# Four graph layers on one core: where stores are issued and awaited, and what stands beside the norms

## The chip, the core and the metric

The kernel runs on one core of a Trainium2 chip. Its engines are TensorE (PE, weight loads PEld), VectorE (DVE), ScalarE (ACT), GpSimd (POOL) and SyncE (SP). SP, ACT and POOL issue transfers; POOL's go through a software queue (q0), those of SP and ACT through hardware queues (q1, q10). The metric is the device time of one execution in microseconds.

## What is computed

A node table `x` (3125 x 64) goes through four layers. Each normalises the rows, clamps them at zero and adds a message-passing layer over 53125 edges:

```python
h = jnp.maximum(_layernorm(x, axis=-1), 0.0)
x = x + _L0_gnn_ref(edge_index, edge_type_64, h, L0_gnn_relation_emb, L0_gnn_W)
h = jnp.maximum(_layernorm(x, axis=-1), 0.0)
x = x + _L1_gnn_ref(h, edge_attr_8, edge_attr_64, edge_weight, ...)
h = jnp.maximum(_layernorm(x, axis=-1), 0.0)
x = x + _L2_gnn_ref(h, edge_index, edge_weight, ...)
h = jnp.maximum(_layernorm(x, axis=-1), 0.0)
x = x + _L3_gnn_ref(h, edge_index, ...)
```

Layer 1 builds each edge's key from the source row times eight edge harmonics (`edge_sh`), and weighs it by a small network of the edge's 64 features:

```python
tp = (x_src[:, :, None] * edge_sh[:, None, :]).reshape(n_edges, d * s)
out1 = jnp.concatenate([x_src, tp], axis=-1)
out2 = _mlp(edge_inv, W1, W2, W3)
return out1 * out2
```

## The kernel before

The program is a chain of blocks. In a block each engine runs its own written-out list; at its end all five engines meet in a barrier, and behind each layer `renew()` (two more barriers, with the semaphores cleared between them) follows. Nothing overlaps across a block's end, except a transfer that nobody waits for. Nodes lie as 128 partitions x 25 blocks x 64 features; edges, padded and sorted, as 440 tiles of 128, taken in 110 groups of four.

`prepare` sorts the edges and ends with `harmonic_rows`. There ScalarE squares the harmonics (`hrsq`), TensorE turns them, ScalarE casts the result to bf16 (part 0 of `hrrows`), and VectorE makes the two remainders (parts 1 and 2), in seven rounds of four quads. SP then stores `hrrows` to `sh2` in memory (the profile writes `sh`), four groups of partitions times three parts, each store 32 partitions x 28 quads x 128 bf16 (256 bytes in a piece), and waits for all twelve:

```python
sp.wait_ge(s_v, 3 * (QUADS // 4))
for g in range(4):
    for j in range(3):
        sp.dma_start(out[g, 8 * j:8 * (j + 1)].rearrange("s t q e -> (s t) q e"),
                     rows[32 * g:32 * (g + 1), j, :, :]).then_inc(s_o, 16)
sp.wait_ge(s_o, 16 * 12)
```

`layer0` begins with the block `l0_start`: SP loads the weights of layer 0 and, early, the key networks of layer 1 (`K.s`, `K.w`, `K3`, the wide `l0K3f`); VectorE prepares small tables, waits for all ten loads of the latter (`s_k`), copies `l0K3f` into `K3` and makes the norm (`layernorm_relu`). Then `layer0_tables` writes the gather table, and `layer0_logits` runs the long loop over the edges: POOL gathers rows of the table, ScalarE loads harmonic rows from `sh2`, and keys for layer 1 are made by the way.

`layer1` and `layer3` begin with a block of loads by SP (`l1_start` with ten, `l3_start` with seven) that waits for their landing; in layer 3 VectorE also adds two bias rows there. Then `norm_and_table` makes the norm `h` and SP stores it to `c.rows` and waits for the landing. Then `split3`, a block of its own, cuts `h` into three bf16 parts in four steps on VectorE. Then the loop over edges starts: SP loads `loc`, POOL gathers from `c.rows`. Layer 3 ends with `layer3_output`.

Of the kernel before, what the change touches and what calls it, by code (L numbers as in the profile page):

```python
# [26 lines left out]
P = 128  # L27
# [4 lines left out]
U = 4  # L32
# [77 lines left out]
def split3(nc, c, name, x):  # L110

    parts = c.sb(name + "parts", [P, BLOCKS, 3, D], BF16, c.layer)
    s_v = c.sem(name + "v")
    with nc.sbuf_tensor(name + "rest", [P, BLOCKS, D], F32) as rest, nc.Block(name) as block:  # L114
        @block.vector
        def _(dve):
            V = nc.vector
            v = Chain(dve, s_v)
            v.link(V.tensor_copy(parts[:, :, 0, :], x[:]))
            v.link(V.tensor_tensor(rest[:], x[:], parts[:, :, 0, :], ALU.subtract))  # L120
            v.link(V.tensor_copy(parts[:, :, 1, :], rest[:]))
            v.link(V.tensor_tensor(parts[:, :, 2, :], rest[:], parts[:, :, 1, :], ALU.subtract))
    return parts
# [15 lines left out]
def program(nc, a, out):  # L139
    with ExitStack() as ctx:  # L140
# [20 lines left out]
        c.s_apart = nc.alloc_semaphore("apart")  # L161
        c.iota = sb("iota", [P, P])
# [224 lines left out]
def layer0(nc, c):  # L387
# [4 lines left out]
    with st:  # L392
# [16 lines left out]
        with ExitStack() as once:  # L409
# [9 lines left out]
            def _(sp):  # L419
# [12 lines left out]
            def _(dve):  # L432
# [3 lines left out]
                def root(ins):  # L436
# [6 lines left out]
                                       bc(c.iota[0:PARTS, 0:8].unsqueeze(2), [PARTS, 8, D]), turnF[:, 0:1], None, ALU.is_equal))  # L443
                dve.wait_ge(s_k, 16 * 10)
# [116 lines left out]
def layer0_logits(nc, c, name, G, L, T1, typ, W1, W2, K3, pick, u, hop):  # L561
# [6 lines left out]
    with ExitStack() as st:  # L568
# [28 lines left out]
        def _(pool):  # L597
            for g in range(GROUPS):
# [41 lines left out]
        def _(act):  # L640
# [50 lines left out]
            edges(0)  # L691
            harmonics(0)
# [119 lines left out]
def norm_and_table(nc, c, name, h, t, scale=None, width=D):  # L812
# [3 lines left out]
    with nc.Block(name) as block:  # L816
        @block.vector
        def _(dve):
# [7 lines left out]
            if scale is not None:  # L826
                v.link(V.tensor_tensor(h[:], h[:], bc(scale[:].unsqueeze(2), [P, BLOCKS, D]), ALU.mult))
            V.tensor_copy(c.tick[:], c.ones[:, 0:1]).then_inc(s_h, 1)

# [213 lines left out]
def layer3(nc, c):  # L1043
# [4 lines left out]
    with st:  # L1048
# [6 lines left out]
        s_in = sem("l3_in"); s_v = sem("l3_v")  # L1055
        with nc.Block("l3_start") as block:
            @block.sync
            def _(sp):
                sp.dma_start(src[:], c.src_dram).then_inc(s_in, 16)
                for i, k in enumerate(("self", "neigh", "var")):  # L1060
                    sp.dma_start(Wt[i][:], a[f"l3_WT_{k}"]).then_inc(s_in, 16)
                    sp.dma_start(row[:, i, :], a[f"l3_b_{k}"].partition_broadcast(P)).then_inc(s_in, 16)
                sp.wait_ge(s_in, 16 * 7)

            @block.vector
            def _(dve):
                v = Chain(dve, s_v)
                dve.wait_ge(s_in, 16 * 7)
                for i in (1, 2):
                    v.link(nc.vector.tensor_tensor(row[:, 0, :], row[:, 0, :], row[:, i, :], ALU.add))  # L1070
        norm_and_table(nc, c, "l3n", h, t)
        with ExitStack() as c.layer:
            parts = split3(nc, c, "l3p", h)
            layer3_edges(nc, c, src, parts, acc)
# [3 lines left out]
def layer3_output(nc, c, h, acc, t, Wt, row):  # L1078
# [6 lines left out]
    with ExitStack() as st:  # L1085
# [242 lines left out]
def layer1(nc, c):  # L1328
# [6 lines left out]
    with st:  # L1335
# [7 lines left out]
        with nc.Block("l1_start") as block:  # L1343
            @block.sync
            def _(sp):
                sp.dma_start(src[:], c.src_dram).then_inc(s_in, 16)
                sp.dma_start(val[:].rearrange("p s f -> p (s f)"), c.val_dram).then_inc(s_in, 16)
                sp.wait_ge(s_w2, 1)
                for b in range(2):
                    for t_ in range(2):  # L1350
                        sp.dma_start(Wl[b * D:(b + 1) * D, t_, b * HEADS:(b + 1) * HEADS],
                                     a["l1_W_logit"][t_ * D:(t_ + 1) * D, :]).then_inc(s_in, 16)
                for b in range(2):
# [1154 lines left out]
```

## Time and profile before

| | us |
|---|---|
| Three runs | 5087.27, 5053.72, 5050.82 |
| Their median | 5053.72 |
| Profiled execution: time | 5079.86 |
| Its span, first to last instruction | 5078.1 |

Engines' busy shares of the span: PE 68%, DVE 63%, POOL 56%, ACT 24%. A busy share is a mean over stages with different limits. In a row of the timeline the first two numbers are the start and the length in us; the bracket at the end is the idle time of that engine just before, and what ended it. `SPq` is a transfer that SP issues: its length is the time of issuing, not of the transfer. `PEq` as a releaser here mostly means a barrier.

### The profile page before, as it was taken

How to read it: one execution, taken by the hardware profiler on the slowest of the kernel's cores; microseconds unless marked ns; L12 is line 12 of the kernel's file. 1: busy time of each engine (PE TensorE's matmuls, PEld its weight loads, DVE VectorE, ACT ScalarE, POOL GpSimd, SP SyncE). 2: the span in 40 equal slices, each digit the busy share in tenths (PEclk: the TensorE clock that was granted, in tenths of full speed). 3: DMA queues.
4: the chain of work that ended last, by engine and by line, in shares of the span. 5: the costliest groups of instructions: out<-in, count | busy, mean ns of one | idle time of the engine just before them, and what ended most of it. 6: DMA issues, size and time to landing. Idle time of an engine off the chain costs nothing. (4 is left out here: it accounts for less than half of the span.)

```text
span 5078.1 us, 95820 instructions
## 1 busy us (share of the span) xinstructions
PE 3456.0 (68%) x19475; PEld 2269.2 (45%) x19476; DVE 3210.3 (63%) x8051; ACT 1229.7 (24%) x4334; POOL 2868.7 (56%) x3304
## 2 busy tenths in 40 slices
PE   0343331799988699997556664788888896655656
PEld 0233331344436444445545553455555572345555
DVE  8977774566657566666722224888888831266665
ACT  0000001233221122221100000677777720011111
POOL 0277770577750277771067774688888810067774
PEclk9999999988879788888855555899999967858686
DMA  0233222567660144442044443111111107422222
GB/s 23 27 58 56 55 49 57 149 206 204 200 164 0 47 131 131 130 129 31 20 122 128 126 128 72 28 33 32 33 33 33 34 4 325 184 54 52 52 52 34
DMA packets 498132, 434.79 MB, mean 86 GB/s; under 512 B 241256, under 2 KB 415110, under 8 KB 492806
## 3 DMA queue, kind: packets, MB, share of 16 engines
q1 hardware_dynamic: 268294, 269.10, 18.0%
q0 software_dynamic: 83712, 87.75, 9.2%
q10 hardware_dynamic: 146048, 77.07, 5.7%
q8 instruction: 28, 0.46, 0.0%
q14 instruction: 50, 0.41, 0.0%
HBM read 321.46 MB, written 112.11 MB: 85 GB/s over the span
## 5 line engine op out<-in xcount | busy, mean ns | idle before, releaser
L1202 POOL DMA_INDIRECT l3aY<-rows,l3src x440 | 424.2, 964 | 511.9 <-POOLq L114 378.2
L1634 ACT ACTIVATE l1vxs<-l1vxa,l1val 128x64 f32<-128x64 f32 x2640 | 649.1, 395 | 226.3 <-POOL l1vxa L1597 221.9
L604 POOL DMA_INDIRECT l0a1R<-table,recS x440 | 424.8, 965 | 348.9 <-POOLq L506 201.1
L1425 POOL DMA_INDIRECT l1aR<-rows,l1src x440 | 415.9, 945 | 360.2 <-POOLq L114 208.5
L1975 POOL DMA_INDIRECT recS_dram<-rbuf,idx x416 | 418.1, 1005 | 355.9 <-DVE idx L2136 239.0
L604 POOL DMA_INDIRECT l0a0R<-table,recS x440 | 426.2, 969 | 259.1 <-issue 130.6
L1609 POOL DMA_INDIRECT adj<-l1vent,l1ventI x440 | 440.8, 1002 | 121.9 <-issue 120.2
L1720 PE MATMUL l1vps_s<-l1vY,l1vH 128*128 128x291 f32 x1760 | 494.2, 423 | 0.7 <-DVE l1acc L1668 0.7
L1303 PE MATMUL l3aps_s<-l3aY,l3aH 128*128 128x193 f32 x880 | 259.8, 460 | 229.0 <-DVE l3aY L1241 229.0
L2200 PE MATMUL ps_sel<-C,HT 128*128 128x25 f32 x832 | 198.0, 391 | 310.4 <-DVE Cc L2105 310.4
L1720 PEld LDWEIGHTS l1vps_s<-l1vY,l1vH 128*128 128x128 f32 x1760 | 317.6, 190 | 161.2 <-issue 84.1
L1733 PE MATMUL l1vps_d<-l1V,l1vg 64*128 64x288 f32 x1760 | 274.1, 430 | 137.7 <-DVE l1vY L1677 137.6
L1668 DVE TENSOR_TENSOR l1acc<-l1acc,l1vps_s 128x582 f32 x440 | 331.9, 754 | 34.6 <-PE l1vps_s L1720 3.5
L1677 DVE TENSOR_TENSOR l1vY<-l1vps_d,l1vxs 128x576 f32<-128x576 f32 x440 | 312.5, 749 | 36.9 <-DVE l1acc L1668 28.8
L2200 PEld LDWEIGHTS ps_sel<-C,HT 128*128 128x128 f32 x832 | 185.4, 328 | 320.9 <-DVE Cc L2105 320.9
L1303 PEld LDWEIGHTS l3aps_s<-l3aY,l3aH 128*128 128x128 f32 x880 | 214.2, 270 | 241.9 <-DVE l3aH L1267 183.7
L1487 DVE TENSOR_TENSOR l1az<-l1aps_q,l1aR 128x256 f32<-128x256 f32 x110 | 46.7, 424 | 417.7 <-DMA l1aR<-rows,l1src 211.4
L1733 PEld LDWEIGHTS l1vps_d<-l1V,l1vg 64*128 64x128 f32 x1760 | 152.0, 186 | 252.9 <-DVE l1vY L1677 230.1
L1541 PEld LDWEIGHTS l1aps_l<-l1Wl,l1ascT 128*128 128x128 f32 x880 | 195.8, 328 | 33.6 <-DVE l1ascT L1493 33.6
L1532 PE MATMUL l1aps_z<-ident,l1az 128*128 128x128 f32 x220 | 75.8, 448 | 193.8 <-DVE l1az L1487 193.8
L1541 PE MATMUL l1aps_l<-l1Wl,l1ascT 128*128 128x8 f32 x880 | 206.2, 364 | 0.0
L2250 ACT ACT_TABLE_LOAD x1 | 1.3, 1283 | 786.6 <-PEq L2205 786.6
(570 smaller groups left out, 7367.6 us busy)
## 6 DMA issues: line engine op xcount, KB each, us to landing
l2A<-adj SPq DMA_DIRECT2D x39, 1600.0 KB, 14.6
adj<-zeros SPq DMA_DIRECT2D x55, 732.0 KB
l1akk<-keys SPq DMA_DIRECT2D x110, 256.0 KB
row<-in_src_by_tile SPq DMA_DIRECT2D x106, 256.0 KB
l0a0loc<-locS_dram SPq DMA_DIRECT2D x111, 128.0 KB
l0a1loc<-locS_dram SPq DMA_DIRECT2D x111, 128.0 KB
l1aloc<-loc_dram SPq DMA_DIRECT2D x111, 128.0 KB
l3aloc<-loc_dram SPq DMA_DIRECT2D x111, 128.0 KB
```

The source lines that it names most:

```text
L604: nc.gpsimd.indirect_dma_start(out=R[y][:, k, :], out_offset=None, in_=c.table, in_offset=bass.IndirectOffsetOnAxis(ap=c.recS[:, g * U + k ...
L1202: nc.gpsimd.indirect_dma_start(out=Y[y][:, k, D:2 * D], out_offset=None, in_=c.rows_flat, in_offset=bass.IndirectOffsetOnAxis(ap=src[:, g ...
L1303: last = T.matmul(ps_s[h][k // 2][:, k % 2, :], H[h][:, k, :], Y[y][:, k, :], start=True, stop=True)
L1425: nc.gpsimd.indirect_dma_start(out=R[h][:, k, :], out_offset=None, in_=c.rows_flat, in_offset=bass.IndirectOffsetOnAxis(ap=src[:, g * U + ...
L1541: last = T.matmul(ps_l[h][:, 2 * j:2 * (j + 1), :], scT[h][:, t_, j * P:(j + 1) * P], Wl[:, t_, :], start=(t_ == 0), stop=(t_ == 1))
L1609: nc.gpsimd.indirect_dma_start(out=c.adj, out_offset=bass.IndirectOffsetOnAxis(ap=entI[h][:, k:k + 1], axis=0), in_=ent[h][:, k:k + 1], in ...
L1634: last = A_.activation(view[:, s, :], xa[h][:, k, :], ACT.Copy, scale=val[:, ds(at + k, 1), 1 + s:2 + s].rearrange("p a f -> p (a f)"))
L1668: V.tensor_tensor(d, d, ps_s[j], ALU.add).then_inc(s_acc, 1)
L1720: last = T.matmul(ps_s[k % 2][:, j, :], H[h][:, k, :], Y[h][:, k, j * HALF_M:(j + 1) * HALF_M], start=True, stop=True)
L1733: last = T.matmul(ps_d[b][:, j, :], g2[h][b * D:(b + 1) * D, k // 2, :], V3[b * D:(b + 1) * D, j * HALF_F:(j + 1) * HALF_F], start=True, s ...
L1975: last = nc.gpsimd.indirect_dma_start(out=c.recS_dram, out_offset=bass.IndirectOffsetOnAxis(ap=idx[h][:, k:k + 1], axis=0), in_=rbuf[h][:, ...
L2200: last = T.matmul(ps_sel[h][:, k, :], HT[h][:, k * P:(k + 1) * P], C[:, h, k, :], start=True, stop=True)
```

## The change

Three things move. The twelve stores of `harmonic_rows` are issued by three engines: SP issues the four of part 0 as soon as ScalarE's last cast is done, and one of part 2; ScalarE issues three of part 2; POOL issues the four of part 1. The block no longer waits for their landing: POOL waits for it before its first gather of layer 0, ScalarE before its first load of harmonic rows; the two semaphores for this are not cleared by `renew()`. In `l0_start` four loads go from SP to ScalarE, and the wait for the loads with the two copies into `K3` goes behind the norm. In layers 1 and 3 the blocks of loads go away: SP issues the loads at the head of `norm_and_table`'s block, and waits for them at its end; the four steps of the split follow the norm in the same block, beside the store of `h`, and use the norm's scratch tile for the remainder. The addition of layer 3's bias rows goes to the head of `layer3_output`.

```diff
@@ split3: steps in the caller's block in place of a block of its own
-def split3(nc, c, name, x):
-    parts = c.sb(name + "parts", [P, BLOCKS, 3, D], BF16, c.layer)
...
+def split3(V, v, x, parts, rest):
+    v.link(V.tensor_copy(parts[:, :, 0, :], x[:]))
+    v.link(V.tensor_tensor(rest[:], x[:], parts[:, :, 0, :], ALU.subtract))
+    v.link(V.tensor_copy(parts[:, :, 1, :], rest[:]))
+    v.link(V.tensor_tensor(parts[:, :, 2, :], rest[:], parts[:, :, 1, :], ALU.subtract))
@@ layer0, l0_start
 sp:
-                    sp.dma_start(K.w[D:P, b * D:(b + 1) * D], a["l1_Wv2"]).then_inc(s_k, 16)
-                    sp.dma_start(K3[b * D:(b + 1) * D, 4, :], a["l1_Wk3"][:, 0:D]).then_inc(s_k, 16)
 act:
+                for b in range(2):
+                    act.dma_start(K.w[D:P, b * D:(b + 1) * D], a["l1_Wv2"]).then_inc(s_k, 16)
+                    act.dma_start(K3[b * D:(b + 1) * D, 4, :], a["l1_Wk3"][:, 0:D]).then_inc(s_k, 16)
 dve:
+                v.link(V.tensor_copy(typ[:], c.recS[:, 0:STEPS, 2]))
+                layernorm_relu(v, V, root, c.x, emb, t)
+                v.link(V.tensor_copy(res[:], emb[:]))
                 dve.wait_ge(s_k, 16 * 10)
                 for b in range(2):
                     v.link(V.tensor_copy(K3[b * D:(b + 1) * D, 0:4, :],
                                          wide[b * D:(b + 1) * D, :].rearrange("p (d c t) -> p t c d", c=4, t=2)[:, b, :, :]))
-                v.link(V.tensor_copy(typ[:], c.recS[:, 0:STEPS, 2]))
-                layernorm_relu(v, V, root, c.x, emb, t)
-                v.link(V.tensor_copy(res[:], emb[:]))
@@ layer0_logits
 pool, ahead of the first gather:
+            if hop == 0:
+                pool.wait_ge(c.s_harmonics, 16 * 8)
+                pool.wait_ge(c.s_middle, 16 * 4)
 act, ahead of harmonics(0):
+            if hop == 0:
+                act.wait_ge(c.s_harmonics, 16 * 8)
+                act.wait_ge(c.s_middle, 16 * 4)
@@ norm_and_table
 dve:
+            if first is not None:
+                first(V)
             layernorm_relu(v, V, root, c.x, h, t)
             V.tensor_copy(c.tick[:], c.ones[:, 0:1]).then_inc(s_h, 1)
+            split3(V, v, h, parts, t.w)
 sp:
+            s_in, landed = loads(sp)
             sp.wait_ge(s_h, 1)
             sp.dma_start(c.rows, h[:]).then_inc(s_o, 16)
+            sp.wait_ge(s_in, landed)
             sp.wait_ge(s_o, 16)
@@ layer3 (layer1 likewise, with its ten loads and the clearing of Wl as first)
-        with nc.Block("l3_start") as block:
...
+        def loads(sp):
+            sp.dma_start(src[:], c.src_dram).then_inc(s_in, 16)
+            for i, k in enumerate(("self", "neigh", "var")):
+                sp.dma_start(Wt[i][:], a[f"l3_WT_{k}"]).then_inc(s_in, 16)
+                sp.dma_start(row[:, i, :], a[f"l3_b_{k}"].partition_broadcast(P)).then_inc(s_in, 16)
+            return s_in, 16 * 7
...
+            norm_and_table(nc, c, "l3n", h, t, parts, loads)
@@ layer3_output, ahead of the first step of VectorE
+            for i in (1, 2):
+                v.link(V.tensor_tensor(row[:, 0, :], row[:, 0, :], row[:, i, :], ALU.add))
@@ harmonic_rows
+        def store(eng, j, stored, quarters=range(4)):
+            for g in quarters:
+                eng.dma_start(out[g, 8 * j:8 * (j + 1)].rearrange("s t q e -> (s t) q e"),
+                              rows[32 * g:32 * (g + 1), j, :, :]).then_inc(stored, 16)
 act:
+            act.wait_ge(s_v, 3 * (QUADS // 4))
+            store(act, 2, c.s_harmonics, (0, 1, 2))
 sp, in place of the twelve stores and their wait:
+            sp.wait_ge(s_c, QUADS // 4)
+            store(sp, 0, c.s_harmonics)
             sp.wait_ge(s_v, 3 * (QUADS // 4))
+            store(sp, 2, c.s_harmonics, (3,))
+        @block.gpsimd
+        def _(pool):
+            pool.wait_ge(s_v, 3 * (QUADS // 4) - 1)
+            store(pool, 1, c.s_middle)
```

POOL's list between the preparation and the first gather of layer 0 stood so (`mespare` belongs to the block ahead of `harmonic_rows`; the `ISA` is part of `renew()`):

```order
L2399 IOTA mespare 128x440
L2369 UNCONDITIONAL_BRANCH
L156 ISA
L596 UNCONDITIONAL_BRANCH
L604 DMA l0a0R<-table,recS 128x128 x440
```

and stands now:

```order
L2405 IOTA mespare 128x440
L2375 UNCONDITIONAL_BRANCH
L2365 UNCONDITIONAL_BRANCH
L2310 DMA sh<-hrrows 32x28x128 x4
L2298 UNCONDITIONAL_BRANCH
L148 ISA
L591 UNCONDITIONAL_BRANCH
L602 DMA l0a0R<-table,recS 128x128 x440
```

POOL had nothing in the block of harmonic rows; now it has four stores there, ahead of the block's barrier.

VectorE's list at the start of layer 1 stood so, from the clearing of the logit weights `l1Wl` to the split's first steps (rows of the norm left out here are the same in both):

```order
L1360 MEMSET l1Wl 128x16
L1343 UNCONDITIONAL_BRANCH
L817 UNCONDITIONAL_BRANCH
L205 TENSOR_REDUCE l1s<-x 128x25
...
L828 COPY tick<-ones 128x1
L816 UNCONDITIONAL_BRANCH
L115 UNCONDITIONAL_BRANCH
L119 CAST l1pparts<-l1h 128x25x64
L120 TENSOR_TENSOR l1prest<-l1h,l1pparts 128x1600
```

and stands now:

```order
L1357 MEMSET l1Wl 128x16
L199 TENSOR_REDUCE l1s<-x 128x25
...
L829 COPY tick<-ones 128x1
L112 CAST l1parts<-l1h 128x25x64
L113 TENSOR_TENSOR l1w<-l1h,l1parts 128x1600
L114 CAST l1parts<-l1w 128x25x64
```

The branches between them, ends of blocks with their barriers, are gone: clearing, norm and split stand in one piece.

## Rows read from the trace of the kernel before

**Rows 1.** Stretches: us, busy us (instructions) by engine, granted clock, DMA share, GB/s.

```profile
822.60:863.20 40.60, 7.63 (x28) 5.00 (x28) 12.78 (x22) 16.68 (x117) 0.00 (x0) 1.00 0.29 68
...
2514.00:2552.00 38.00, 0.00 (x0) 0.00 (x0) 18.76 (x16) 0.23 (x1) 0.00 (x0) 0.50 0.30 89
4427.60:4460.30 32.70, 0.00 (x0) 0.00 (x0) 18.68 (x16) 0.23 (x1) 0.00 (x0) 0.50 0.17 37
```

**Rows 2.** Timeline, end of the harmonic rows to the start of layer 0.

```profile
839.84 0.59 ACT L2339 CAST hrrows<-hrps 128x512 bf16<-128x512 f32 x1 [1.10 <-PE hrps L2351]
...
841.48 0.43 DVE L2320 CAST hrrows<-hrrest 128x512 bf16<-128x512 f32 x1
841.94 0.69 DVE L2321 TENSOR_TENSOR hrrows<-hrrest,hrrows 128x512 bf16<-128x512 f32 x1
842.66 15.44 SPq L2360 DMA_DIRECT2D sh<-hrrows  x12
863.23 0.57 SPq L420 DMA_DIRECT2D l0WT<-in_l_WT  x1
```

**Rows 3.** SP's waits, 840 to 930: us in total, times, longest.

```profile
SPq L2302 <- DMA sh<-hrrows: 3.6, 1, 3.6
```

**Rows 4.** Timeline, layer 0's start.

```profile
870.22 0.60 SPq L428 DMA_DIRECT2D l0K<-in_l_Wk  x1
872.37 0.80 DVE L446 COPY l0K<-l0K3f 64x256 f32<-64x256 f32 x2 [8.10 <-DMA l0K<-in_l_Wk]
...
881.65 0.23 ACT L457 ACTIVATE l0s<-l0s 128x25 f32<-128x25 f32 x1 [17.13 <-DVE l0s L210]
...
885.14 0.99 DVE L450 COPY l0res<-l0emb 128x1600 f32<-128x1600 f32 x1
```

**Rows 5.** Timeline, start of layer 1.

```profile
2516.51 0.07 DVE L1360 MEMSET l1Wl<- 128x16 f32 x1 [2.05 <-PEq L157]
...
2521.68 0.60 SPq L1355 DMA_DIRECT2D l1V<-in_l_Wv  x1
2526.83 1.82 DVE L205 TENSOR_REDUCE l1s<-x 128x25 f32<-128x1600 f32 x1 [10.25 <-PEq L1343]
...
2538.37 0.38 SPq L838 DMA_DIRECT2D rows<-l1h  x1
2544.00 1.82 DVE L119 CAST l1pparts<-l1h 128x1600 bf16<-128x1600 f32 x1 [5.66 <-PEq L816]
...
2549.57 1.82 DVE L122 TENSOR_TENSOR l1pparts<-l1prest,l1pparts 128x1600 bf16<-128x1600 f32 x1
```

**Rows 6.** Timeline, start of layer 3.

```profile
4427.65 0.33 SPq L1059 DMA_DIRECT2D l3src<-src_dram  x1
...
4434.06 0.48 DVE L1070 TENSOR_TENSOR l3row<-l3row 128x64 f32<-128x64 f32 x2 [7.63 <-DMA l3row<-in_l_b_var]
4435.06 1.82 DVE L205 TENSOR_REDUCE l3s<-x 128x25 f32<-128x1600 f32 x1 [0.52 <-PEq L1056]
...
4452.25 1.82 DVE L119 CAST l3pparts<-l3h 128x1600 bf16<-128x1600 f32 x1 [5.68 <-PEq L816]
```

**Rows 7.** A stretch in layer 0's tables, while the table is stored.

```profile
913.00:915.00 2.00, 0.00 (x0) 0.00 (x0) 1.97 (x2) 0.00 (x0) 0.00 (x0) 1.00 1.00 290
```

**Rows 8.** Timeline, VectorE in that stretch.

```profile
913.38 1.82 DVE L550 TENSOR_TENSOR l0u<-l0u,l0T 128x1600 f32<-128x1600 f32 x1
```

**Rows 9.** Timeline, POOL's first gather of layer 0.

```profile
920.11 0.98 POOL L604 DMA_INDIRECT l0a0R<-table,recS  x1 [113.69 <-POOLq L506]
```

**Rows 10.** The store's line: length in ns (least, median, most), first and last start.

```profile
L2360 SPq DMA_DIRECT2D sh<-hrrows x12: 336/1438/1472, 842.7 to 856.7; - x12
```

**Rows 11.** A stretch in the middle of the twelve stores.

```profile
848.00:850.00 2.00, 0.00 (x0) 0.00 (x0) 0.00 (x0) 0.00 (x0) 0.00 (x0) 1.00 0.64 153
```

**Rows 12.** POOL's groups by line: busy us, mean ns, idle before.

```profile
L604 POOL DMA_INDIRECT l0a0R<-table,recS x440 | 426.2, 969 | 259.1 <-issue 130.6 <-POOLq L506 113.7 <-ACT l0G L658 13.6
...
L1975 POOL DMA_INDIRECT recS_dram<-rbuf,idx x416 | 418.1, 1005 | 355.9 <-DVE idx L2136 239.0 <-issue 116.9
```

More of the change, by code:

```diff
@@ L107, in blocks_at @@
     return some(nc, engine, blk[:, 0, :], g * U, U * groups, BLOCKS - 1)
-def split3(nc, c, name, x):
-    parts = c.sb(name + "parts", [P, BLOCKS, 3, D], BF16, c.layer)
[L113 to L123, printed above, removed]
+def split3(V, v, x, parts, rest):
[3 more added lines that the diff above has]
+    v.link(V.tensor_tensor(parts[:, :, 2, :], rest[:], parts[:, :, 1, :], ALU.subtract))
 def rows_of_slots(T, out, onehot, parts, blk):
@@ L161, in program @@
         c.s_apart = nc.alloc_semaphore("apart")
+        c.s_harmonics = nc.alloc_semaphore("harmonic_rows_stored")
+        c.s_middle = nc.alloc_semaphore("harmonic_rows_middle_stored")
         c.iota = sb("iota", [P, P])
@@ L809, in _, with norm_and_table @@
                 iteration(i)
-def norm_and_table(nc, c, name, h, t, scale=None, width=D):
+def norm_and_table(nc, c, name, h, t, parts, loads, first=None):
     sem = c.sem
@@ L824, in root @@
                 dve.wait_ge(s_r, 1)
+            if first is not None:
+                first(V)
             layernorm_relu(v, V, root, c.x, h, t)
-            if scale is not None:
-                v.link(V.tensor_tensor(h[:], h[:], bc(scale[:].unsqueeze(2), [P, BLOCKS, D]), ALU.mult))
             V.tensor_copy(c.tick[:], c.ones[:, 0:1]).then_inc(s_h, 1)
+            split3(V, v, h, parts, t.w)
         @block.scalar
@@ L1054, in layer3 @@
         acc = sb("l3acc", [P, BLOCKS, WIDE], F32, st)
-        s_in = sem("l3_in"); s_v = sem("l3_v")
-        with nc.Block("l3_start") as block:
[L1057 to L1073, printed above, removed]
+        s_in = sem("l3_in")
+        def loads(sp):
[4 more added lines that the diff above has]
+            return s_in, 16 * 7
+        with ExitStack() as edges:
+            parts = sb("l3parts", [P, BLOCKS, 3, D], BF16, edges)
+            norm_and_table(nc, c, "l3n", h, t, parts, loads)
             layer3_edges(nc, c, src, parts, acc)
@@ L1342, in layer1, with loads, clear_logit_weights @@
         s_in = sem("l1_in"); s_w2 = sem("l1_w2")
[L1343 to L1353, printed above, removed]
-                    sp.dma_start(V3[b * D:(b + 1) * D, 0:OUTER], a["l1_Wv3"][:, D:F1]).then_inc(s_in, 16)
-                    sp.dma_start(V3[b * D:(b + 1) * D, OUTER:F1], a["l1_Wv3"][:, 0:D]).then_inc(s_in, 16)
-                sp.wait_ge(s_in, 16 * 10)
-            @block.vector
-            def _(dve):
-                nc.vector.memset(Wl[:], 0.0).then_inc(s_w2, 1)
+        def loads(sp):
+            sp.dma_start(src[:], c.src_dram).then_inc(s_in, 16)
+            sp.dma_start(val[:].rearrange("p s f -> p (s f)"), c.val_dram).then_inc(s_in, 16)
+            sp.wait_ge(s_w2, 1)
+            for b in range(2):
+                for t_ in range(2):
+                    sp.dma_start(Wl[b * D:(b + 1) * D, t_, b * HEADS:(b + 1) * HEADS],
+                                 a["l1_W_logit"][t_ * D:(t_ + 1) * D, :]).then_inc(s_in, 16)
+            for b in range(2):
+                sp.dma_start(V3[b * D:(b + 1) * D, 0:OUTER], a["l1_Wv3"][:, D:F1]).then_inc(s_in, 16)
+                sp.dma_start(V3[b * D:(b + 1) * D, OUTER:F1], a["l1_Wv3"][:, 0:D]).then_inc(s_in, 16)
+            return s_in, 16 * 10
+        def clear_logit_weights(V):
+            V.memset(Wl[:], 0.0).then_inc(s_w2, 1)
         with ExitStack() as keys:
@@ L1364, in layer1 @@
             t = Scratch(s=sb("l1s", [P, BLOCKS], F32, keys), w=sb("l1w", full, F32, keys))
-            norm_and_table(nc, c, "l1n", h, t)
-            c.layer = keys
-            parts = split3(nc, c, "l1p", h)
+            parts = sb("l1parts", [P, BLOCKS, 3, D], BF16, keys)
+            norm_and_table(nc, c, "l1n", h, t, parts, loads, clear_logit_weights)
             layer1_logits(nc, c, src, parts, L, G, Wl)
@@ L2355, in _ @@
         def _(sp):
-            out = c.sh2.rearrange("(q g r t e) -> g r t q e", g=4, r=PARTS, t=U, e=P)
+            sp.wait_ge(s_c, QUADS // 4)
+            store(sp, 0, c.s_harmonics)
             sp.wait_ge(s_v, 3 * (QUADS // 4))
-            for g in range(4):
-                for j in range(3):
-                    sp.dma_start(out[g, 8 * j:8 * (j + 1)].rearrange("s t q e -> (s t) q e"),
-                                 rows[32 * g:32 * (g + 1), j, :, :]).then_inc(s_o, 16)
-            sp.wait_ge(s_o, 16 * 12)
+            store(sp, 2, c.s_harmonics, (3,))
[3 more added lines that the diff above has]
+            store(pool, 1, c.s_middle)
 def matrix_entries(nc, c, prev, nxt):
```

3 lines of the change are left out of this document (2 added, 1 removed).

## The prediction

> **What bounds the kernel now.** I read the stretches first, because the program is a chain of blocks that end in a barrier of all engines: what a block loses at its joint, nothing later gives back. Three joints take 40.6 us (harmonic rows), 38.0 us (into layer 1) and 32.7 us (into layer 3), with TensorE and POOL at or near zero in each [rows 1]. They are bounded by a single engine or transfer at a time. The timelines of these stretches then show which. After harmonic rows, VectorE ends at 842.63 and SP issues twelve stores one after the other for 15.44 us; layer 0 starts at 863.23 [rows 2]. SP waits 3.6 us more for the last landing [rows 3], to 861.7, so the end of the block and the two barriers behind it take 1.5 us. In layer 0's start VectorE sits idle 8.10 us for weights [rows 4]. Into layer 1 it waits 10.25 us for the loads block and 5.66 us for the store of the rows [rows 5]; into layer 3 the same two waits are 7.63 and 5.68 us [rows 6]. The long loops between the joints are not touched by the change.
>
> **Layer 0's start.** Twelve loads on SP become eight on SP and four on ScalarE; the two copies of K3 go behind the norm, with their wait. The 8.10 us of idle [rows 4] stand on the path; the instructions on VectorE stay the same, so the block shortens by 8.1. What could be late next: the last load, issued at 870.22 plus about 2 us, is needed only when the norm and the copy behind it are over: at 886.1 before [rows 4], less 8.1 and the 0.8 of the two copies that no longer stand ahead, so 877.2; and fewer are queued on SP. ScalarE issues four loads (4 x 0.6 = 2.4 us, by SP's rate) and loads its table ahead of the square root, which it ran at 881.65 [rows 4] and will run at about 872.7: nine us are there for some four. Cover is ample: **-8.1 us**.
>
> **Joint of layer 1.** The norm now starts beside the loads. VectorE cleared its tile at 2516.51 and started the norm at 2526.83; now it starts at 2516.6: 10.25 us [rows 5]. The four steps of the split (2544.00 to 2551.4, so 7.4 us) follow the norm directly, beside the store, which takes away the 5.66 us of wait. The hiding work must be longer than what it hides: the store, issued at 2538.37, was over 5.1 us later (2544.00 less 0.5 for a change of blocks), and the split lasts 7.4. So the split ends last with 2.3 us to spare; without that cover the price would be the store's excess only. SP must have issued its ten loads before the store: it is done at 2522.3 [rows 5] and the store is due at 2528.1. Does VectorE slow down beside transfers? Its 1600-wide subtraction took 1.82 us while the DMA engines were fully busy [rows 7, 8], as in the quiet joint. **-15.9 us**.
>
> **Joint of layer 3.** By the same steps: the norm starts at 4427.7 in place of 4435.06 (7.35), and 5.68 of wait go [rows 6], 13.0 in all. The two additions of bias rows (0.48 us) move from under no cover to the head of the output block, where VectorE's chain comes first: +0.5. **-12.5 us**.
>
> **Harmonic rows: the uncertain part.** The final wait for landing goes (the first use stands beside POOL's first gather, at 920.11 [rows 9], nearly 60 us after SP's wait was over, so the new waits there should be met on arrival). What is left on the path is *issuing*, since the block's barrier wants every engine. SP issued one store quickly and then one per 1.44 us [rows 10] while the DMA engines were only 0.64 busy at 153 GB/s [rows 11]; so a queue, not the engines, set the pace. SP now has five: from 840.45 (ScalarE's last cast ends, [rows 2]) 0.34 + 4 x 1.44 gives 846.5; ScalarE has three from 842.65, ending at 845.9. If the two queues share one pace, eight in a row end at 851.
>
> The Trainium skill ("DMA: Bandwidth & Descriptors", "Issuing engines are not separate DMA queues") speaks against spreading: all issuers use the same 16 engines, and it saves only issue time, usually small. The share of 0.64 says that issue time is what is large here; if the engines were the limit, the stores would land as late as now, after the barrier, and the sum would not move, since no one waits for that landing.
>
> POOL has the other four, from 841.95 (last cast of VectorE, [rows 2]). The trace has no plain store from POOL. The nearest rows are its gathers and scatters of 128 rows: 0.97 and 1.00 us, whether a row has 512 bytes or 16, plus 130.6 us of issue over 440, 0.30 each, so 1.27 [rows 12]. A store has 32 x 28 = 896 pieces of 256 bytes, seven times as many. **Bounds**: if the price is per instruction, 4 x 1.27 = 5.1 us and POOL is done at 847; then the block ends between 847 and 851, layer 0 starts 1.5 later, 10.7 to 14.7 us earlier than now. If it is per piece, 7 x 1.27 = 8.9 per store, 35.6 in all: POOL ends at 877.5, layer 0 starts at 879, 15.8 us *later* than now. I take 5 us per store: nearer to per piece, because the gathers' time doesn't depend on bytes and so must lie in the pieces, and below it because a plain store reads no index for each piece and pays what is fixed once. Then POOL ends at 862 and layer 0 starts at 863.5: **0 us**. Even at 4.9, POOL only just replaces SP's wait by its own: the twelve stores lose their landing wait and gain a slow issuer. What is queued behind POOL is only the barrier, but all five engines wait there.
>
> The Trainium skill ("DMA: Bandwidth & Descriptors", "Anatomy of one DMA — SWDGE (gpsimd) path") says that many descriptors can be emitted before their cost shows, which would be the cheap end: 50 us in all. No row here shows it.
>
> **Sum.** 8.1 + 15.9 + 12.5 + 0 = 36.5 us. The profiled execution had a span of 5078.1 and a time of 5079.86, 26 us over the median of the three runs, 5053.72; the joints hold fixed waits, which I carry over to the median: 5053.7 - 36.5 = **5017 us**, 0.7% less.
>
> **Rivals.**
> (a) POOL's stores are cheap (1.3 to 2.3 us each): 36.5 + 10.7 to 14.7 gives 5002 to 5007. For it: POOL's time didn't grow with bytes; against it: each of its rows had the same 128 pieces. Chance 0.2.
> (b) POOL's stores cost as much per piece as a gather: 36.5 - 15.8 = 20.7, so 5033. For it: same engine, same queue. Chance 0.15.
> (c) Slower than before: POOL's stores outweigh the three other gains. Break-even for the harmonic block alone is 4.9 us per store ((861.7 - 841.95) / 4); for the whole change it is (861.7 + 36.5 - 841.95) / 4 = 14.1, 15.7 ns per piece, twice what the gathers show (9.9 ns with the gap). At 16 us per store the kernel takes 5061. Only a much costlier walk over a three-dimensional pattern could do that; chance 0.05.
> (d) The change doesn't do what it says in layers 1 and 3: the store of the rows, now on SP behind loads of some 2 MB, lands later than the split ends, or the norm is slowed by them. The store would have to land over 2.3 us later to cost anything; if all 5.7 us came back twice, 5028. Chance 0.08.
> My forecast, POOL near its break-even (3 to 7 us per store, 5009 to 5025), keeps 0.52.
>
> **Range and chances.** The bounds of POOL's price make 5002 to 5033. The two lower runs shown differ by 3 us and the third lies 33 above, so I add 7 us at each end: 4995 to 5040. One percent, 50.5 us, is about what a measurement of this kernel can tell from no change: under 5003.2 only rival (a) with a good run gets, 0.16; above 5104 almost nothing, 0.04 with an unforeseen stall; the rest 0.80.
>
> **What would show it.** In the new profile: (1) a group of four POOL stores of harmonic rows, whose mean is the disputed price; the idle time of VectorE between its last cast or subtraction there and layer 0 tells the sum directly; (2) K3's copies behind the norm with no idle before them; (3) the norms of layers 1 and 3 starting within 0.2 us of SP's first load, the split with no idle before it, and the first loads of the loops 15.9 and 13 us nearer to their joint's start; (4) no wait at POOL's first gather. I am wrong if POOL's stores take under 3 or over 7 us, if the split no longer ends last, or if the long loops change, which no term here touches.

## The result and the profile after

The changed kernel took 5007.43 us in the median of four runs (5007.28 to 5014.48), the kernel before 5052.27 in the runs beside it (5045.19 to 5087.27): ratio 0.9895, 95% interval 0.9851 to 0.9938. That is 44.8 us less; 36.5 were forecast, and 5017 us.

The profiled execution of the changed kernel took 5007.32 us (span 5005.6). The one before had a span of 5078.1, so the two spans differ by 72.5 us, far more than the medians. Half of this has nothing to do with the change; it is one stage whose granted clock differs from execution to execution. The stretch in which layer 1's output is turned and multiplied, in the kernel before and then in the changed one (columns as in [rows 1]):

```profile
4104.70:4186.00 81.30, 81.02 (x354) 74.48 (x355) 19.48 (x43) 17.67 (x48) 0.00 (x0) 0.51 0.00 1
```

```profile
4082.70:4128.30 45.60, 45.31 (x355) 41.60 (x356) 19.11 (x43) 17.66 (x48) 0.00 (x0) 1.00 0.00 1
```

The same instructions (one record differs) keep TensorE busy in both; at a granted clock of 0.51 (1.2 GHz) they take 81.3 us and at 1.00 (2.4 GHz) 45.6, a difference of 35.7. Shortly ahead of it, in the loop over the edges, TensorE was busy 32.9 of 40 us at 0.99 in the one (4060 to 4100) and 32.3 of 40 at 0.94 in the other (4040 to 4080), so these rows do not tell what decides. Terms of a few microseconds must therefore be read at the joints, not from times. There the three stretches of [rows 1] now read:

```profile
820.10:853.95 33.85, 7.64 (x28) 5.01 (x28) 12.79 (x22) 16.66 (x117) 3.08 (x4) 1.00 0.39 79
2505.84:2525.34 19.50, 0.00 (x0) 0.00 (x0) 18.13 (x15) 0.23 (x1) 0.00 (x0) 0.50 0.58 173
4366.53:4386.02 19.49, 0.00 (x0) 0.00 (x0) 18.14 (x14) 0.23 (x1) 0.00 (x0) 0.50 0.28 61
```

In layers 1 and 3 the joint has shrunk to about VectorE's own work: 18.1 busy of 19.5 us, where it was 18.8 of 38.0 and 18.7 of 32.7.

**Harmonic rows.** The timeline where they end, which answers to [rows 2]:

```profile
837.99 5.24 SPq L2310 DMA_DIRECT2D sh<-hrrows  x5
...
839.47 0.69 DVE L2323 TENSOR_TENSOR hrrows<-hrrest,hrrows 128x512 bf16<-128x512 f32 x1
839.74 3.08 POOL L2310 DMA_DIRECT2D sh<-hrrows  x4 [35.77 <-DVE hrrows L2322]
840.20 9.02 ACTq L2310 DMA_DIRECT2D sh<-hrrows  x3
853.99 0.56 SPq L414 DMA_DIRECT2D l0WT<-in_l_WT  x1
...
854.04 0.14 DVE L431 CAST l0turn<-iota_p 24x1 int32<-24x1 f32 x1 [13.87 <-PEq L149]
```

SP is done at 843.2, POOL by its own rows at 842.8, ScalarE at 849.2; yet layer 0 starts at 854.0. Who comes last is seen only in the instructions of the block's end, by line; DRAIN is the last one that an engine runs before it reports there (length in ns; start):

```profile
L2298 POOLq DRAIN  x1: 11051/11051/11051, 841.1 to 841.1; - x1
L2298 SPq DRAIN  x1: 123/123/123, 843.3 to 843.3; - x1
L2298 ACTq DRAIN  x1: 153/153/153, 849.3 to 849.3; - x1
```

POOL's Drain lasts until 852.2, twelve microseconds after VectorE's last step. The four stores cost the block 839.7 to 852.2, 12.4 us or 3.1 each, of which their own rows show only a quarter. VectorE's idle time ahead of layer 0 fell from 20.64 (the first row here, from the kernel before) to 13.87 us: 6.8 gained where 0 was forecast.

```profile
863.27 0.14 DVE L439 CAST l0turn<-iota_p 24x1 int32<-24x1 f32 x1 [20.64 <-PEq L157]
...
886.97 1.82 DVE L543 COPY l0t0rows<-l0emb 128x1600 f32<-128x1600 f32 x1 [0.51 <-PEq L409]
```

**Layer 0's start**, which answers to [rows 4]: the copies of the key networks now follow the norm with no bracket, so with no idle time.

```profile
867.01 0.99 DVE L438 COPY l0res<-l0emb 128x1600 f32<-128x1600 f32 x1
868.03 0.80 DVE L441 COPY l0K<-l0K3f 64x256 f32<-64x256 f32 x2
...
869.67 1.82 DVE L538 COPY l0t0rows<-l0emb 128x1600 f32<-128x1600 f32 x1 [0.52 <-PEq L403]
```

From VectorE's first step to the first of the tables it is 15.63 us; in the trace before it was 863.27 to 886.97 (the two rows above), 23.70.

**Layer 1** (answers to [rows 5]) and **layer 3** (to [rows 6]), timeline:

```profile
2505.91 1.82 DVE L199 TENSOR_REDUCE l1s<-x 128x25 f32<-128x1600 f32 x1 [2.04 <-PEq L149]
...
2517.33 1.81 DVE L112 CAST l1parts<-l1h 128x1600 bf16<-128x1600 f32 x1
2517.44 0.38 SPq L841 DMA_DIRECT2D rows<-l1h  x1
...
2522.89 1.82 DVE L115 TENSOR_TENSOR l1parts<-l1w,l1parts 128x1600 bf16<-128x1600 f32 x1
2525.34 0.34 SPq L1430 DMA_DIRECT2D l1aloc<-loc_dram  x1
...
4366.53 0.33 SPq L1062 DMA_DIRECT2D l3src<-src_dram  x1
4366.57 1.82 DVE L199 TENSOR_REDUCE l3s<-x 128x25 f32<-128x1600 f32 x1 [1.27 <-PEq L149]
...
4378.00 1.81 DVE L112 CAST l3parts<-l3h 128x1600 bf16<-128x1600 f32 x1
```

Norm and loads start together, the split follows the norm without idle, and the split's end at 2524.71, not the store's landing (5.2 us after its issue, at 2522.6), lets the loop go. By VectorE, from the clearing of `l1Wl` to the end of the split, layer 1 went from 34.88 ([rows 5]: 2516.51 to 2551.39) to 18.80 us, 16.1 less; layer 3's stretch from 32.70 to 19.49, some 13.1 less (the first begins 0.05 us early).

### The profile page after: what moved, and what is told of

Read it like the earlier page. It is cut to its first block and busy times, and to the rows that moved or that the text cites. A ratio compares the mean times of both kernels' runs of the same rounds, so it can differ in the third digit from the quotient of the medians.

```text
span 5005.6 us, 95776 instructions
## 1 busy us (share of the span) xinstructions
PE 3416.6 (68%) x19475; PEld 2230.8 (45%) x19476; DVE 3214.3 (64%) x8051; ACT 1230.1 (25%) x4334; POOL 2866.9 (57%) x3308
## 3 DMA queue, kind: packets, MB, share of 16 engines
q1 hardware_dynamic: 261590, 267.43, 18.8%
```

## The experiments

The questions were: do the parts of the sum add up as the waits of before say; what makes POOL's Drain long (theory W, POOL writes descriptors at a fixed price per store; theory L, the Drain waits for its transfers to land, which compete with the others'); and does the Drain matter at all. Each verdict on a term of some microseconds rests on the joint in the trace, and the times that expectations name are not used for it: between executions of the changed kernel alone they vary from 4990 to 5056 us. Lines of code are those of each kernel.

**Harmonic rows as before.**

```diff
-            store(act, 2, c.s_harmonics, (0, 1, 2))
-            store(sp, 0, c.s_harmonics)
-            store(sp, 2, c.s_harmonics, (3,))
-            store(pool, 1, c.s_middle)
+            for g in range(4):
+                for j in range(3):
+                    store(sp, j, c.s_harmonics, (g,))
+            sp.wait_ge(c.s_harmonics, 16 * 12)
```

> The changed kernel with the harmonic rows alone put back as before: SP issues all twelve stores and waits for their landing in the block. In the changed kernel VectorE is idle 13.87 us between its last subtraction there and layer 0; in the kernel before it was 20.64. If the new way of storing gives the difference: idle 20.6, time 5007.4 + 6.8 = 5014. If the difference was one of executions: idle near 14, time 5007.

The row of VectorE's first step in layer 0:

```profile
857.21 0.14 DVE L431 CAST l0turn<-iota_p 24x1 int32<-24x1 f32 x1 [20.61 <-PEq L149]
```

The old idle time came back to within 0.03 us: the 6.8 us belong to the new stores. (The two waits at the first uses in layer 0 went with them.) The time of eight runs, 4998 to 5049, could not have told it.

**POOL's stores alone.**

```diff
-            store(act, 2, c.s_harmonics, (0, 1, 2))
-            store(sp, 0, c.s_harmonics)
-            store(sp, 2, c.s_harmonics, (3,))
 l0_start, sp, behind the loads:
+                store(c, sp, 0, c.s_harmonics)
+                store(c, sp, 2, c.s_harmonics)
```

> POOL's four stores stand alone in the block; SP issues the other eight after its loads in the next block (the tile lives on, and four tensors of layer 0 share its place). POOL's Drain lasted 11.05 us with all twelve. Theory W, the Drain waits while POOL writes descriptors at about 3.1 us per store whatever else runs: Drain 11, VectorE idle 13.9. Theory L, the Drain waits for transfers that compete with eight others: 0.92 MB, first packet 3.2 us after the first issue, then 3.2 us at 290 GB/s to 5.4 us at 170 GB/s: Drain 5 to 7.5, idle 8 to 10.5.

The block's end:

```profile
L2316 POOLq DRAIN  x1: 6551/6551/6551, 842.2 to 842.2; - x1
```

The stores' own line with the time from issue to landing:

```profile
L2308 POOL DMA_DIRECT2D sh<-hrrows x4: 748/763/829, 840.8 to 843.1; - x4
...
DMA to landing us min/median/max: 3.6/4.9/5.4
```

VectorE's first step in layer 0:

```profile
850.70 0.14 DVE L438 CAST l0turn<-iota_p 24x1 int32<-24x1 f32 x1 [9.47 <-PEq L149]
```

The same four instructions, each 0.76 us as before, now hold the block for 8.0 us (840.8 to 848.8), not 12.4: a fixed price W is out. The last store, issued at 843.1, landed 5.4 later, at 848.5; the Drain ended at 848.8. In the changed kernel the last of POOL's stores was issued at 842.1, landed 9.9 later, at 852.0, and the Drain ended at 852.2.

**Two of POOL's four.**

```diff
+            store(sp, 1, c.s_harmonics, (2, 3))
...
-            store(pool, 1, c.s_middle)
+            store(pool, 1, c.s_middle, (0, 1))
```

> POOL issues two of its four stores, SP the other two (SP seven, ScalarE three). W: POOL is done 6.2 us after its first issue, at about 846; then ScalarE's three stores (840.2 + 9.0) end the block at 849.2: VectorE idle 10.9, time 5004.4. L: the same 2.75 MB pass the same engines, POOL's last packet comes at most 2 us earlier: idle 12 to 14, time 5005.5 to 5007.4.

The block's end, and VectorE's first step in layer 0:

```profile
L2298 POOLq DRAIN  x1: 8797/8797/8797, 837.4 to 837.4; - x1
...
L2298 SPq DRAIN  x1: 123/123/123, 848.5 to 848.5; - x1
```

```profile
850.06 0.14 DVE L431 CAST l0turn<-iota_p 24x1 int32<-24x1 f32 x1 [12.69 <-PEq L149]
```

Half as many stores, and POOL is held 9.3 us from its first issue (836.95 to 846.2), longer than by four of them alone. That is against a fixed price again (W gave 6.2). L had the size wrong too: POOL's part was to be over at most 2 us earlier, and counted from VectorE's last subtraction its Drain ended after 8.8 us in place of 12.0. Here SP ends last, since its seven stores take until 848.4; the idle time of 12.7 lies in L's range, but for that reason.

**No store on POOL.**

```diff
-            store(act, 2, c.s_harmonics, (0, 1, 2))
+            store(act, 1, c.s_middle, (3,))
+            store(act, 2, c.s_harmonics)
...
+            store(sp, 1, c.s_middle, (0, 1, 2))
...
-            store(sp, 2, c.s_harmonics, (3,))
-            store(pool, 1, c.s_middle)
```

> POOL issues none: SP seven (from 838.0), ScalarE five (from 840.2). If two hardware queues keep the pace of one alone each, 1.44 us per store: SP ends at 838.0 + 0.34 + 6 x 1.44 = 847.0, ScalarE at 840.2 + 0.34 + 4 x 1.44 = 846.3; VectorE idle 8.7, time 5002. If the queues share one pace (twelve at 1.23 to 1.44 us from 838): end at 852.5 to 855, idle 14 to 16.5, time 5007.5 to 5010.

The timeline:

```profile
836.02 9.77 SPq L2310 DMA_DIRECT2D sh<-hrrows  x7
...
838.23 8.96 ACTq L2310 DMA_DIRECT2D sh<-hrrows  x5
...
848.82 0.14 DVE L431 CAST l0turn<-iota_p 24x1 int32<-24x1 f32 x1 [10.61 <-PEq L149]
```

Neither expectation: twelve stores were out in 11.2 us (836.0 to 847.2), 0.93 us each, between the 1.44 of one queue and the 0.72 of two undisturbed. Two hardware queues slow each other in issuing but still beat one. And the block ends 3.3 us earlier than with POOL's help.

**All twelve on POOL.**

```diff
-            store(act, 2, c.s_harmonics, (0, 1, 2))
...
-            store(sp, 0, c.s_harmonics)
-            store(sp, 2, c.s_harmonics, (3,))
...
+            store(pool, 0, c.s_harmonics)
...
             store(pool, 1, c.s_middle)
...
+            store(pool, 2, c.s_harmonics)
```

> The changed kernel with all twelve stores of the harmonic rows on POOL. If POOL's Drain ends with its last landing and its queue moves bytes as it did alone (0.92 MB in some 6 us): 2.75 MB take 18 us from 840, VectorE idle some 19 to 20 us, time 5013. If each piece costs POOL as a gather's does (8.9 us a store, rival b of the prediction): Drain of about 105 us, idle over 100. If each store costs 3.1 us: 37 us from 838, idle 36.

The block's end, the stores' own line, and VectorE's first step in layer 0:

```profile
L2298 POOLq DRAIN  x1: 13697/13697/13697, 841.5 to 841.5; - x1
```

```profile
L2310 POOL DMA_DIRECT2D sh<-hrrows x12: 748/748/829, 836.4 to 844.6; - x12
```

```profile
857.12 0.14 DVE L431 CAST l0turn<-iota_p 24x1 int32<-24x1 f32 x1 [18.82 <-PEq L149]
```

Twelve stores hold POOL from 836.4 to 855.2, 18.8 us: 1.6 each, so 2.75 MB at 146 GB/s over the whole, near SP's single queue before (153 GB/s in the middle of its stores, [rows 11]). This agrees with L; rival (b)'s price of 8.9 us per store is refuted, and so is any price of POOL's own near the 5 us that the forecast took.

**The two halves of the joints in layers 1 and 3.** First the split back in a block of its own, then the loads:

```diff
 loads_only, norm_and_table
-            split3(V, v, h, parts, t.w)
...
+    with nc.Block(name + "p") as block:
...
+            split3(nc.vector, Chain(dve, s_p), h, parts, t.w)
 split_only, norm_and_table
+    with nc.Block(name + "s") as block:
...
+            s_in, landed = loads(sp)
+            sp.wait_ge(s_in, landed)
...
+                first(nc.vector)
...
-            s_in, landed = loads(sp)
...
-            sp.wait_ge(s_in, landed)
```

> The changed kernel with the split of layers 1 and 3 back in a block of its own behind the store of the rows; the loads stay beside the norm. If the two parts of each joint add up as the waits of before say: first load to first loop load takes 19.50 + 5.7 = 25.2 us in layer 1 and 19.49 + 5.7 = 25.2 us in layer 3, with VectorE idle 5.7 us ahead of the split. If the store now lands later because SP issues it behind the loads (rival d): idle over 6.5 us. If the split beside the store gave nothing: 19.5.

The first step of the split in both layers, from the timeline:

```profile
2519.03 1.82 DVE L112 CAST l1parts<-l1h 128x1600 bf16<-128x1600 f32 x1 [5.71 <-PEq L817]
...
4384.78 1.82 DVE L112 CAST l3parts<-l3h 128x1600 bf16<-128x1600 f32 x1 [5.71 <-PEq L817]
```

The joints took 25.3 us (2501.74 to 2527.07) and 25.6 (4367.51 to 4393.14), 0.1 and 0.4 over the sum. The wait for the store is 5.71 in both, where it was 5.66 and 5.68 in the kernel before: standing behind ten loads (seven in layer 3) has not made it later, so that half of rival (d) is out.

> The changed kernel with the loads of layers 1 and 3 back in a block of their own ahead of the norm; the split stays beside the store. If the waits add up: layer 1 takes 19.50 + 10.2 = 29.7 us from its first load to its first loop load, layer 3 19.49 + 7.4 = 26.9 (its two additions of bias rows stay in the output block; the block's end alone costs some 0.5). If loads beside the norm slow the norm, so that taking them away gives some of it back: under 28 and 26.

The first step of the norm:

```profile
2516.32 1.82 DVE L199 TENSOR_REDUCE l1s<-x 128x25 f32<-128x1600 f32 x1 [10.17 <-PEq L815]
...
4386.25 1.82 DVE L199 TENSOR_REDUCE l3s<-x 128x25 f32<-128x1600 f32 x1 [8.26 <-PEq L815]
```

The joints took 29.8 us (2506.0 to 2535.8) and 26.8 (4379.2 to 4406.0), the sum to 0.1 us. Norm and split run no faster without the loads beside them, so the other half of rival (d) is out too.

**Layer 0's start, order and queues apart.**

```diff
 copies_first, dve
+                dve.wait_ge(s_k, 16 * 10)
+                for b in range(2):
+                    v.link(V.tensor_copy(K3[b * D:(b + 1) * D, 0:4, :],
...
                 layernorm_relu(v, V, root, c.x, emb, t)
                 v.link(V.tensor_copy(res[:], emb[:]))
-                dve.wait_ge(s_k, 16 * 10)
...
 loads_on_sp
+                    sp.dma_start(K.w[D:P, b * D:(b + 1) * D], a["l1_Wv2"]).then_inc(s_k, 16)
+                    sp.dma_start(K3[b * D:(b + 1) * D, 4, :], a["l1_Wk3"][:, 0:D]).then_inc(s_k, 16)
-                    act.dma_start(K.w[D:P, b * D:(b + 1) * D], a["l1_Wv2"]).then_inc(s_k, 16)
-                    act.dma_start(K3[b * D:(b + 1) * D, 4, :], a["l1_Wk3"][:, 0:D]).then_inc(s_k, 16)
```

> The changed kernel with the wait for the key networks and their two copies ahead of the norm again in layer 0's start; the four loads stay on ScalarE. In the changed kernel the block takes 15.63 us on VectorE, from 854.04 to the first step of the tables at 869.67. Theory order: the copies' place gives the 8.1 us, except for what two queues save: the last load is issued at block start + 4.5 in place of + 7.0, lands 2.1 later, so VectorE waits from + 1.0 to + 6.6: 5.6 us of idle, block 21.2. Theory queues: the split of the loads gives most of it: idle under 2, block under 18.

The copies' row in the timeline:

```profile
859.88 0.80 DVE L438 COPY l0K<-l0K3f 64x256 f32<-64x256 f32 x2 [6.08 <-DMA l0K3f<-in_l_Wk]
```

The block took 21.7 us (852.79 to 874.48): 6.1 more than in the changed kernel, for the order alone.

> The changed kernel with all twelve loads of layer 0's start on SP again; the copies stay behind the norm. Theory order: the last load lands some 9.5 us after the block's start, the copies come at + 14.0: no idle ahead of them, block 15.6 as now. Theory queues: block longer by 2 us or more.

The same row here:

```profile
865.47 0.80 DVE L443 COPY l0K<-l0K3f 64x256 f32<-64x256 f32 x2
```

No bracket, and 851.48 to 867.10 is 15.62 us. All the gain is the order's; moving four loads to ScalarE is worth nothing once the copies stand behind the norm, though with the copies ahead it was worth the 2 us between 8.10 and 6.08.

**Stores behind the barrier.** If only the wait at the block's end costs, most stores should be issued where nothing waits.

```diff
 harmonic_rows
-            store(act, 2, c.s_harmonics, (0, 1, 2))
...
-            store(sp, 2, c.s_harmonics, (3,))
...
-            store(pool, 1, c.s_middle)
 l0_start
+                store(c, sp, 2, c.s_harmonics)
                 sp.dma_start(WT[:], a["l0_WT"]).then_inc(s_w, 16)
...
+                store(c, pool, 1, c.s_middle)
...
-                v.link(V.tensor_copy(res[:], emb[:]))
...
                 v.link(V.tensor_copy(RW[:], ps_rw[:]))
+                dve.wait_ge(c.s_harmonics, 16 * 8)
+                dve.wait_ge(c.s_middle, 16 * 4)
+                v.link(V.tensor_copy(res[:], emb[:]))
```

> The changed kernel with only part 0 of the harmonic rows stored in the block (four by SP, beside VectorE's last steps); POOL stores part 1 and SP part 2 at the head of layer 0's start, from a tile that lives on (four tensors of layer 0 share its place; one copy of the norm goes last, behind a wait for the stores). If only issuing beside a barrier costs: SP is done some 2.5 us after VectorE's last subtraction, VectorE idle 4 to 4.5 us in place of 13.87, the block of layer 0's start 15.6 to 17 us, so the tables start 20 to 21.5 us after the last subtraction in place of 29.5, and the time is 8 to 9.5 below the changed kernel's: 4998 to 4999. Rival: the stores collide with the weights behind them (SP's loads stand behind four stores, and POOL's share the engines): the copies wait, the block takes over 21 us and less than 5 us are left.

Timeline of the block:

```profile
840.51 0.14 DVE L441 CAST l0turn<-iota_p 24x1 int32<-24x1 f32 x1 [3.06 <-PEq L149]
...
844.70 4.94 SPq L420 DMA_DIRECT2D l0WT<-in_l_WT  x1
...
858.12 0.80 DVE L450 COPY l0K<-l0K3f 64x256 f32<-64x256 f32 x2 [4.64 <-DMA l0K3f<-in_l_Wk]
```

The wait fell to 3.06 us, better than expected, but a new one came: SP's first load behind the four stores took 4.94 us to issue, and the key networks came 4.64 us late. Tables start 23.3 us after the last subtraction (29.5 in the changed kernel): 6.2 gained, between the two expectations. The time did not show it: a median of 5036.99 us in twelve runs, and 5038.74 for the changed kernel beside it. So the last kernel puts the stores behind the loads.

```diff
-                store(c, sp, 2, c.s_harmonics)
                 sp.dma_start(WT[:], a["l0_WT"]).then_inc(s_w, 16)
...
+                store(c, sp, 2, c.s_harmonics)
                 sp.wait_ge(s_k, 16 * 10)
```

> The kernel of rows_later with SP's four stores of part 2 behind its eight weight loads instead of ahead of them. There VectorE was idle 3.06 us ahead of layer 0, but its copies of the key networks waited 4.64 us, and the tables started 23.3 us after the last subtraction. If those 4.64 us come from SP's queue behind the stores: no idle ahead of the copies now, the last store lands some 15 to 16 us after the block's start, the last copy of the norm waits at most 1.5 us for it, and the tables start 18.7 to 20.2 us after the last subtraction in place of the changed kernel's 29.5: 9.3 to 10.8 us less. Rival: POOL's four stores slow the loads by sharing the engines: 2 us or more of idle ahead of the copies stay, tables after 20.7 us or more.

Timeline of the block's end:

```profile
853.29 0.80 DVE L450 COPY l0K<-l0K3f 64x256 f32<-64x256 f32 x2
...
855.73 0.99 DVE L456 COPY hrrows<-l0emb 128x1600 f32<-128x1600 f32 x1 [1.31 <-DMA sh<-hrrows]
...
857.24 1.82 DVE L550 COPY l0t0rows<-l0emb 128x1600 f32<-128x1600 f32 x1 [0.52 <-PEq L408]
```

No idle ahead of the copies, 1.31 us for the last store, and tables 20.0 us after the last subtraction (837.25 to 857.24): 9.5 less than in the changed kernel, as expected. By time the two cannot be told apart: 0.9891 (0.9839 to 0.9943) of the kernel before, against 0.9904 (0.9868 to 0.9939) for the changed kernel's repetition.

**The changed kernel again.**

> The changed kernel once more. If the joints are fixed and the long stages vary: VectorE idle 13.9 ahead of layer 0, 19.5 us in each of the two joints, as before; a time of 5007 where layer 1's output runs at a granted clock of 1.00 (45.6 us), some 36 us more where it runs at 0.5 (81.3 us).

VectorE's idle time ahead of layer 0 was 13.87, the joint of layer 1 19.5 us (2501.69 to 2521.20), and that of layer 3 19.5 (4406.5 to 4426.0). The span was 5054.1, with layer 1's output as follows:

```profile
4085.90:4167.20 81.30, 81.02 (x355) 74.46 (x356) 19.46 (x43) 17.66 (x48) 0.00 (x0) 0.51 0.00 1
```

That accounts for 35.7 of the 48.5 us between the two spans of one kernel. The output of layer 3 took most of the rest: from its first addition (L1097) to the end of the span it was 41.8 us in the first profile and 52.0 here, at a mean granted clock of 0.75 and 0.60. In the twelve runs here three lie between 4990 and 5002 and nine between 5025 and 5056; of 29 runs of the kernel before, eight lie between 5036 and 5058 and 21 between 5078 and 5103. The means of the lower groups differ by 50.0 us, those of the upper by 45.4. That the groups are those of this stage's clock is shown only for the profiled executions, and there not without overlap: in eight of the thirteen profiles of kernels with the change or parts of it, one matmul that turns layer 1's output took 273 ns, and the time was 4997 to 5028; in the other five it took 421 ns, and the time was 5026 to 5056.

## Why the prediction was right

The forecast of 5017 missed by 10 us and lay inside its range; three of its four terms were measured as foretold, the fourth was wrong in its mechanism and off in size. The narrow band for 3 to 7 us per store, 5009 to 5025, was missed; the time lies between it and the 5002 to 5007 of rival (a). That the time itself came so near is in part luck: the same kernel later had a median of 5038.74 in twelve runs, where the kernel before had 5084.32. The difference, 45.6 us, held.

- **Layer 0's start, -8.1.** Measured 8.07 (23.70 to 15.63). Reason confirmed by moving the copies alone; the four loads on ScalarE are not needed.
- **Joint of layer 1, -15.9.** Measured -16.1 (34.88 to 18.80). Its two waits proved additive: 10.25 and 5.66 of before are 10.17 and 5.71 where one of them is put back. The split ended last, as foretold, and VectorE's 1.82 us did not grow beside transfers.
- **Joint of layer 3, -12.5.** Measured -13.1 in the joint, +0.45 for the two additions (225 ns each, L1097): -12.7.
- **Harmonic rows, 0.** Measured -6.8. The step that failed is "I take 5 us per store", and with it the premise that only issuing is left on the path. By the sign that the prediction named (wrong if POOL's stores take under 3 us) this term was wrong: their own rows show 0.76 us, though the 3.1 us for which each held the block lie just above.

The sum by the runs is 8.1 + 16.1 + 12.7 + 6.8 = 43.7, where the medians differ by 44.8; the rest is within what the times vary. POOL's first gather of layer 0 found no new wait: it starts 33.2 us after the first step of the tables (902.87, 869.67), 33.1 before. The long loops, which the prediction took as unchanged, are not quite settled: from the first step of the tables to layer 1's first load it was 1629.5 us before (886.97 to 2516.43) and 1636.2 and 1635.9 in the two profiles of the changed kernel (869.67 to 2505.84 in the first). In the eleven other kernels, which all have most of the change, it lies between 1628 and 1639, so the change need not be the reason, but one profile of the kernel before cannot exclude it.

What took the place of that step is not only another price. The prediction set the price of POOL's *issuing*, from gathers with an index in each row, and held that nobody waits for landing any more. All those gathers had 128 pieces, so their rows could not tell a price per instruction from one per piece, and 5 us is the middle of the bounds of 1.27 and 8.9, not "nearer to per piece". (Nor is 15.7 ns "twice" 9.9; it is 1.6 times.) In the runs POOL issues a store in 0.76 us, and the block waits for its Drain, which ended 0.1 to 0.3 us after the last of POOL's stores had landed (852.2 and 852.0; 848.8 and 848.5 alone; 846.2 and 846.1 for two). In the other four profiles with stores by POOL it is 0.1 to 0.6: 848.4 and 848.1 in the repetition, 855.2 and 854.6 with all twelve, and 852.7 and 852.4, 848.9 and 848.8 where POOL stores in the next block.

So the final wait for landing, which the change takes out of the program, stayed for POOL's third of the stores. It stayed for POOL's alone: SP's and ScalarE's last stores landed at 854.3 and 855.5 in the changed kernel, their Drains were over at 843.4 and 849.5, and layer 0 started at 854.0. That a transfer nobody waits for reaches across a block's end, as the description of the kernel before has it, holds here for their stores and not for POOL's. What the Drain waits for inside the chip is inferred from this coincidence in time and from its length, which changed with the other queues' traffic while POOL's four instructions stayed the same (11.05 against 6.55 us); it was not observed directly. Work of POOL on its stores that other traffic slows down would lengthen the Drain too; that the Drain ends right behind the last landing each time speaks for landing.

The Trainium skill ("DMA: Bandwidth & Descriptors", "Anatomy of one DMA — SWDGE (gpsimd) path"), as the prediction cited it, has descriptors emitted before their cost shows; the rows agree for the issue (0.76 us, where the gathers show 0.97 to 1.00 in [rows 12]), and show where the cost turned up. The value of 3.1 us per store is no property of POOL: alone it was 2.0, for two among ten others 4.6, for all twelve 1.6.

The forecast for ScalarE was off too. Counted from the end of VectorE's last subtraction (842.63 there, 840.16 in the changed kernel), it was to end after 3.3 us (845.9), or after 8.4 (851) if two queues share one pace; it ended after 9.1 (849.2), with 7.4 us in its third store. The row of 0.64 busy share [rows 11] was read as a queue that sets the pace with engines to spare. In the changed kernel, three queues at once in the stretch 843 to 850:

```profile
843.00:850.00 7.00, 0.00 (x0) 0.00 (x0) 0.00 (x0) 0.00 (x0) 0.00 (x0) 1.00 0.95 182
```

The busy share rose by half, to 0.95, the bytes by a fifth, to 182 GB/s. The Trainium skill ("DMA: Bandwidth & Descriptors", "Issuing engines are not separate DMA queues") says that all issuers share the same engines, so that spreading saves issue time only. These rows mostly agree; 0.93 us per store with two queues against 1.44 with one is the issue time that it saved. The landings agree more fully. In the changed kernel ScalarE's third store, issued at 841.8, landed last, after 13.7 us:

```profile
L2310 ACTq DMA_DIRECT2D sh<-hrrows x3: 373/1153/7427, 840.2 to 841.8; - x3
...
DMA to landing us min/median/max: 2.9/9.2/13.7
```

From the first issue to the last landing the twelve stores took 17.5 us (838.0 to 855.5) with three queues, 18.2 without POOL (836.0 to 854.2), 18.2 with POOL alone (836.4 to 854.6) and 19.0 in the kernel before (842.7 to 861.7). So spreading brought the bytes to memory only 1.5 us sooner. By the same rows, the rest of the 6.8 us comes from the first store's being issued 2.2 us ahead of the end of VectorE's last step, not behind it, and from the block's end 3.3 us ahead of the last landing; together 7.0, less 0.3 for a longer change of blocks. No run takes these three parts one by one.

Of the rivals, (a) had the sign right for POOL's own rows (0.76 us, below its 1.3), and 2.0 us alone and 1.6 for all twelve lie in its 1.3 to 2.3, but not the gain (6.8 us, not 10.7 to 14.7), since the block still waited beside other traffic. (b) is refuted by the run with all stores on POOL, (c) by the result itself, and (d) by the two runs with split and loads apart.

## What to carry to other kernels

A wait of a whole block at a joint can be costed almost exactly from the idle time in its rows, as long as what is put beside it lasts longer; such terms add up. An issue that is moved to POOL's software queue is not free at a barrier: look at the Drain at the block's end, not at the store's own row, and issue stores that nobody needs yet behind the barrier, and there behind the loads that somebody does need. Before a total of a few microseconds is trusted, find the stage whose granted clock differs between executions, and read the joint in place of the time.

## What was not expected of the hardware

- A POOL store of 896 pieces of 256 bytes shows 0.75 to 0.84 us in its own row in every run here; its cost appears in POOL's Drain at the block's end, 6.55 us after four stores alone and 13.7 after twelve.
- Twelve stores by POOL alone held it 18.8 us for 2.75 MB; SP's hardware queue in the kernel before needed 19.0 from its first issue to the last landing.
- A store on ScalarE's queue took 0.37 us to issue for the first, 1.15 for the second and 7.4 for the third, with two other queues at work. A load of 32 KB behind four stores took 4.94 us to issue on SP, where it takes 0.56 otherwise.
- One stage of layer 1 runs at a granted clock of 0.51 or 1.00 in different executions of the same program, 81.3 or 45.6 us.
